# Expert stage of a routed feed-forward layer: four of TensorE's eight waits per tile are left out

## The edit

Four waits per turn are taken out of TensorE's program. Four stay: for the gather, the gate weights, the up weights and the finished activation. Nothing else is changed.

```diff
                 def turn_slots(i, u):
                     pe.wait_ge(gathered[u], 4 * (experts_off + i) - 4 * u + 16)
-                    wait(pe, slot_ht_ready, experts_off + i - 1)
                     pe.transpose(psum[:, 7 * (u % 2), 0:P], slot_h[:, u, :], ident[:, :]).then_inc(slot_turned, 1)
 
                 def gate_and_up(i, u):
-                    pe.wait_ge(slot_ht_ready, experts_off + i + 1)
-                    wait(pe, act_done, experts_off + i - 1)
+
                     pe.wait_ge(gate_fetched, experts_off + i + 1)
                     pe.wait_ge(up_fetched, experts_off + i + 1)
 
                 def down(i, u):
                     pe.wait_ge(act_done, experts_off + i + 1)
-                    wait(pe, slot_ready, experts_off + i - 1)
                     at = weights_at[(u + 2) % 4]
```

## What the kernel has to compute

```python
for e in range(Wg.shape[0]):
    gate = jax.nn.silu(h @ Wg[e].T)
    up = h @ Wu[e].T
    oe = rmsnorm(gate * up @ Wd[e].T, enorm_w[e])
    out = out + gates[:, e:e + 1] * oe
```

## Where the time went without the edit

| what | before |
|---|---|
| time, median of 3 runs | 1620.36 us |
| the profiled execution: its own time, and its span | 1629.06 us, 1627.3 us |
| busy over the span: PE, DVE, ACT, POOL | 80%, 64%, 53%, 58% |
| PE busy between 400 and 500 us, inside the first expert stage | 98.07 of 100 us |
| PE busy between 1240 and 1340 us, inside the second | 97.95 of 100 us |
| granted TensorE clock in both stretches | 1.00 |
| starts of the gate matmuls in the second turn of three loop passes in a row | 399.90, 411.88, 423.85 us |

### Its profile

One profiled execution on the slowest core, in us unless ns is written; L12 is line 12 of the kernel. 1 busy time (PEld: TensorE's weight loads), 2 busy tenths in 40 slices (PEclk: granted clock), 3 DMA queues, 4 the chain that ended last, 5 costly groups with the idle time before them and its releaser, 6 DMA issues. The chain is left out here.

```text
span 1627.3 us, 36521 instructions
## 1 busy us (share of the span) xinstructions
PE 1303.1 (80%) x9368; PEld 1134.2 (70%) x9369; DVE 1037.0 (64%) x2892; ACT 868.3 (53%) x2779; POOL 943.5 (58%) x973
## 2 busy tenths in 40 slices
PE   5823999999999936898888666923999999999926
PEld 4712999999999925455555344912999999999925
DVE  4598444444444478699999997697444444444478
ACT  4645555555555555544444323836555555555555
POOL 4301677767767522698888665501677767767521
PEclk8855999999999956799999997955999999999966
DMA  6410111111111152000000000300111111111155
GB/s 177 154 72 9 42 46 44 44 44 44 44 43 46 38 150 67 1 2 0 0 0 0 1 1 13 91 1 7 44 44 44 44 46 44 45 43 46 38 157 163
DMA packets 83286, 78.88 MB, mean 48 GB/s; under 512 B 11424, under 2 KB 72480, under 8 KB 82848
## 3 DMA queue, kind: packets, MB, share of 16 engines
q1 hardware_dynamic: 65824, 42.04, 9.2%
q0 software_dynamic: 17408, 36.24, 7.9%
HBM read 47.28 MB, written 30.97 MB: 48 GB/s over the span
## 5 line engine op out<-in xcount | busy, mean ns | idle before, releaser
L1007 DVE TENSOR_TENSOR act_t<-silu,psum 128x512 f32<-128x512 f32 x272 | 187.0, 688 | 306.2 <-ACT silu L599 305.5
L741 POOL DMA_INDIRECT out_dram<-slot_out,scatter_now x272 | 270.5, 994 | 167.5 <-DVE slot_out L1012 83.8
L734 POOL DMA_INDIRECT slot_h<-h_dram,gather_now x272 | 272.3, 1001 | 87.2 <-issue 70.3
L408 PE MATMUL psum<-slot_ht,ln 128*128 128x128 f32 x2176 | 299.5, 281 | 11.4 <-issue 6.9
L411 PE MATMUL psum<-slot_ht,ln_t 128*128 128x128 f32 x2176 | 289.0, 276 | 0.0
L420 PE MATMUL psum<-w_down,act_t 128*128 x2176 | 287.6, 275 | 1.2 <-DVE act_t L1007 1.2
L408 PEld LDWEIGHTS psum<-slot_ht,ln 128*128 128x128 f32 x2176 | 266.1, 193 | 29.7 <-issue 24.5
L411 PEld LDWEIGHTS psum<-slot_ht,ln_t 128*128 128x128 f32 x2176 | 266.5, 193 | 0.0
L420 PEld LDWEIGHTS psum<-w_down,act_t 128*128 128x128 f32 x2176 | 264.8, 192 | 1.6 <-issue 1.6
L599 ACT ACTIVATE silu<-psum 128x512 f32<-128x512 f32 x272 | 162.0, 595 | 170.3 <-PE psum L411 170.1
L1002 DVE COPY ln<-w_gate 128x512 f32 x272 | 115.7, 426 | 129.3 <-PE psum L411 125.4
(11 more groups left out here) (182 smaller groups left out, 2195.7 us busy)
## 6 DMA issues: line engine op xcount, KB each, us to landing
wide<-out_dram SPq DMA_DIRECT2D x64, 264.0 KB, 3.3
h_dram<-h SPq DMA_DIRECT2D x32, 256.0 KB, 2.3
slot_h<-h_dram,gather_now POOLq DMA_INDIRECT x272, 2.6
out_dram<-slot_out,scatter_now POOLq DMA_INDIRECT x272, 2.3
out_x<-x SPq DMA_DIRECT2D x16, 256.0 KB, 3.5
w_gate<-in_wg SPq DMA_DIRECT2D x1, 2048.0 KB, 7.9
w_up<-in_wu SPq DMA_DIRECT2D x1, 2048.0 KB, 12.4
w_down<-in_wd SPq DMA_DIRECT2D x1, 2048.0 KB, 16.8
```

The lines of the kernel that those rows point to most:

```text
L408: pe.matmul(psum[:, 1 + u % 2, c * P:(c + 1) * P], gate_now[:, u % 2, c * P:(c + 1) * P], slot_ht[:, u % 2, :], start=True, stop=True)
L734: pool.indirect_dma_start(out=slot_h[:, u % 4, :], out_offset=None, in_=h_dram[:, :], in_offset=bass.IndirectOffsetOnAxis(ap=gather_now[:, ...
L741: pool.indirect_dma_start(out=out_dram[:, :], out_offset=bass.IndirectOffsetOnAxis(ap=scatter_now[:, u:u + 1], axis=0), in_=slot_out[:, u ...
L1007: dve.tensor_tensor(act_t[:, u % 2, :], silu[:, u % 2, :], psum[:, 3 + u % 2, :], ALU.mult).then_inc(act_done, 1)
```

## On the chip

Run time went down by 0.77%.

| what | before | after |
|---|---|---|
| time, median of 4 runs each | 1621.55 us (1619.69 to 1627.53) | 1608.42 us (1607.20 to 1609.30) |
| ratio of after to before, 95% interval | | 0.9923 (0.9899 to 0.9947) |
| the profiled execution: its own time, and its span | 1629.06, 1627.3 us | 1607.20, 1605.4 us |
| granted TensorE clock, mean over the span | 0.892 | 0.893 |
| one loop pass of four tiles, gate matmul to gate matmul (median of the trace's passes) | 11.98 us | 11.81 us |

A forecast was written before the change was run, and what follows sets the result against it. TensorE's matmul stream was taken to set the pace, and the pass to hang on a ring through VectorE: 10 us saved off the ring, perhaps 1.5 us on it, so 1619 us, no change; range 1611 to 1623 us.

The forecast's parts named there:

- The ring: Second turn of a pass: down product, VectorE's scaling, register loads, gate copy, gate matmuls; said to set the pass, 0.43 us gap.
- this is a closed ring through VectorE that no removed wait stands in: Second turn's gap: the wait for the gate weights stays, so TensorE, up to 0.15 us earlier, waits that much longer.
- 0.02 us a pass: Gain granted on the ring through VectorE: perhaps 0.02 us in each of 68 passes, 1.5 us.
- The alternative named in the prediction: Second turn's gap also from the sequencer's late arrival: whole 10 us come through, 1610 us; faster by over 0.5% given 0.17.
- about 0.05 us for each wait: First turn after the loop head: price per removed wait behind a sequencer that just loaded registers, from 0.22 us for four.
- 0.15 us for the first turn: Loop head: three removed waits save about 0.15 us a pass, 10 us over 68 passes, but off the ring.

## Afterwards

### Why the prediction was wrong

The forecast was 1619 us and no change, with a range down to 1611; the kernel took 1608.42 us against 1621.55 us, 0.77% less.

**The ring was read rightly.** Each engine runs a loop of four turns, one tile a turn. The prediction said that the length of a loop pass is set in its second turn, by a ring through VectorE: down product, scaling, register loads, copy of the gate weights, gate matmuls. The trace after the change has the same 3.86 us from the down product to the copy and the same 1.90 us of idle VectorE, and everything that TensorE gained in the first turn was lost again there. With only the waits of the transpose and of the down product left out, the first turn's transpose came 0.105 us earlier and the time stayed (ratio 0.9994, interval 0.9966 to 1.0023).

**The step that failed: "this is a closed ring through VectorE that no removed wait stands in".** Two of the four removed waits stood in it, behind the one that stays. The link from the end of the gate copy (411.63 us) to the gate matmuls' weight load (411.85) was left standing as if it were a fixed price, and all that the prediction granted the ring was 0.02 us a pass, without a reason. In truth TensorE's sequencer stood at the wait for the gate copy with more waits of the same matmul still ahead of it, because the compiled program had them in the order gate copy, up copy and activation, turned tile. It worked them off one by one after the release: the record of the gate wait itself at 411.7, that of the up and activation waits at 411.8, 51 ns each, then the load, which carries the last one. With the two waits out, the wait for the gate copy moved onto the matmul itself and the load came 0.05 us after the copy. That is 0.17 us on the ring where the prediction had put 0.02. The pass went from 11.980 to 11.808 us, and 68 times this 0.172 us are 11.7 of the measured 12.5 us.

**The main cause of the measured outcome is the place of the wait for the gate copy, not the number of waits.** With only the two removed waits of the gate-and-up matmuls left out, the pass is 11.808 us, the whole gain. With all eight waits kept and only the gate wait written first in its function, so that the compiled program carries it on the matmul, the link is 0.05 us, the pass 11.81 us and the kernel takes 1605.93 us against 1620.39 us (ratio 0.9897, interval 0.9867 to 0.9928), as fast as the change within the intervals. With the change in place but its two remaining waits swapped, so that one instruction follows the release, the link is 0.12 us, the pass 11.87 us and the time 1614.78 us. So waits that another wait already covers were not free here, although they did not block: they were worked off late.

**The alternative named in the prediction had the size and not the reason.** It priced at 1610 us the case that the gap ahead of the second turn's gate matmuls, too, comes from a sequencer that arrives late. The sequencer did not come late: with only the waits of the transpose and of the down product left out, the first turn's transpose came 0.105 us earlier, and the gate matmuls of the second turn still started their load 0.22 us after the copy. The sequencer was there in time and then had work left, so the nearness of 1610 to the measured time is luck. The trace of the kernel before held the signs: the two records at 411.7 and 411.8 lie behind the end of the copy; and, on another engine and so only a hint, VectorE's scaling began 0.12 us after ScalarE's sum of squares had ended (406.09 to 406.21), while this release took 0.22 us, and the profile called that gap "issue" and not a wait for VectorE.

**The price of a wait was near, in part by luck.** The prediction took about 0.05 us for each wait that the sequencer works off, from 0.22 us for four; but by its own reading 0.11 of these 0.22 us are the distance between transpose and gate matmuls in any undisturbed turn. Its 0.15 us for the first turn came out as 0.19: the transpose's load came 0.094 us earlier behind the fourth turn's down product, and the gate matmuls' load followed it 0.092 us sooner (medians). The records are 51 ns, but two waits can share one instruction, and the step from one instruction to the next is longer: 0.066 us of pass for the one extra instruction of the swapped kernel, 0.172 us for what stood behind the release before.

### What to carry to other kernels

When an instruction has several waits, ask which is released last and what the sequencer still has to do behind it; look in the compiled order, since it need not be that of the source. Put the wait for the latest producer on the instruction itself and the others ahead of it, where they are worked off before the release if the engine comes early; here that gave the same gain as removing them, with every wait kept. Time that is saved off the ring that sets the pace, as the 0.105 us of the transpose here, brings nothing. An idle gap that ends shortly after its producer and is called "issue" is worth splitting: compare the distance from the producer's end with that of other releases in the trace, and look for records of the sequencer in it.

### What the runs showed of the hardware

- A release on the engine's own instruction reached TensorE's weight load 0.053 us after the end of VectorE's copy (median of the passes, three kernels); with the gate wait in an instruction of its own ahead of it 0.116 us, and with one more wait instruction behind that, as in the kernel before, 0.221 us.
- The register load at the head of TensorE's loop, four registers, has a record of 1.00 us (median 1001 ns over 70 of them). VectorE's, six registers, has one of 1.41 us, and in the pass shown it lies from 409.4 to 410.8, inside the 1.90 us for which VectorE is idle between its scaling and its gate copy. So most of that idle stretch of the ring is this one instruction. The profile puts the stretch down to TensorE's up matmuls (L411), but the last of these had ended at 410.73 us (409.67 plus 1.06), before the load had. No run made it shorter, so what that would bring is not shown.

```profile
L993 DVEq TENSOR_LOAD <-tile_expert x70: 1400/1406/1657, 156.5 to 1542.3; - x70
```
